# GpSimd's order inside a slot of the local attention: power, carried keys, the rotation sum in two halves, the key's norm

**Profiler page.** One profiled execution on the slowest core, in us unless ns is written; L12 is line 12 of the kernel. 1 busy time (PEld: TensorE's weight loads), 2 busy tenths in 40 slices (PEclk: granted clock), 3 DMA queues, 4 the chain that ended last, 5 costly groups with the idle time before them and its releaser, 6 DMA issues. The chain is left out here.

```text
span 5797.1 us, 142985 instructions
## 1 busy us (share of the span) xinstructions
PE 5247.6 (91%) x46548; PEld 3130.0 (54%) x46548; DVE 4111.8 (71%) x8327; ACT 3595.0 (62%) x10714; POOL 3474.3 (60%) x3696
## 2 busy tenths in 40 slices
PE   7999999999999985899999999899999999999997
PEld 4666566565666652333433433566656666565664
DVE  5888888888888862344434443688888888888885
ACT  4887778777787760022222222587777877777775
POOL 6888778777877751000000000788777777787784
PEclk8999999999999995588977897899999999999998
DMA  2121121212112111000000000212121121211211
GB/s 71 45 58 45 50 50 42 55 45 52 48 42 55 45 31 21 0 1 1 1 1 1 1 1 1 70 44 57 44 53 48 42 56 44 52 49 45 52 45 31
DMA packets 297778, 216.57 MB, mean 37 GB/s; under 512 B 83197, under 2 KB 294681, under 8 KB 296217
## 3 DMA queue, kind: packets, MB, share of 16 engines
q1 hardware_dynamic: 296984, 206.69, 14.1%
HBM read 41.87 MB, written 1.05 MB: 7 GB/s over the span
## 5 line engine op out<-in xcount | busy, mean ns | idle before, releaser
L742 ACT ACTIVATE prob<-ps,nmx,inv 128x96 f32<-128x96 f32 x3072 | 1284.1, 430 | 309.6 <-PE ps L673 266.1
L545 POOL TENSOR_TENSOR rot<-t 128x512 f32<-128x512 f32 x768 | 1026.8, 1337 | 714.8 <-DVE t L820 661.7
L549 POOL TENSOR_TENSOR inv<-ssm,neg_half 128x8 f32<-128x8 f32 x768 | 1415.7, 1843 | 0.0
L828 DVE TENSOR_TENSOR prob<-prob,rec 128x384 f32<-128x384 f32 x768 | 912.8, 1189 | 26.2
L627 PE MATMUL ps<-w_qkv,xs 128*128 128x512 f32 x1536 | 877.4, 654 | 59.0 <-DVE t L820 39.5
L1287 ACT ACTIVATE ptl<-ps_l 128x1024 f32<-128x1024 f32 (+1 forms) x288 | 281.1, 976 | 967.3 <-PE ps_l L1162 733.4
L836 DVE TENSOR_REDUCE mx<-ps 128x4 f32<-128x384 f32 x768 | 424.1, 552 | 377.5 <-PE ps L654 374.8
L673 PE MATMUL ps<-ident,prob 128*96 128x128 f32 x3072 | 475.7, 278 | 214.1 <-DVE prob L828 213.2
L742 ACT ACTIVATION_READ_ACCUMULATOR prob<-ps,nmx,inv 128x1 f32 x3072 | 622.8, 203 | 0.0
L820 DVE TENSOR_TENSOR t<-ps,tab_s 128x256 f32<-128x256 f32 x1536 | 572.0, 414 | 0.0
L735 ACT COPY vt<-ps 128x256 f32<-128x256 f32 x768 | 285.3, 371 | 435.2 <-PE ps L665 424.2
(11 more groups left out here) (201 smaller groups left out, 8635.7 us busy)
## 6 DMA issues: line engine op xcount, KB each, us to landing
vs<-vt SPq DMA_DIRECT2D x768, 96.0 KB, 2.2
vs<-vt SPq DMA_DIRECT2D x768, 64.0 KB, 2.0
vs<-vt SPq DMA_DIRECT2D x768, 32.0 KB, 1.8
xs<-x_a SPq DMA_DIRECT2D x384, 32.0 KB, 1.9
w_qkv<-in_L_ffn_Wqkv SPq DMA_DIRECT2D x48, 256.0 KB, 3.8
w_qkv<-in_L_ffn_Wqkv SPq DMA_DIRECT2D x48, 128.0 KB, 3.4
w_o<-in_L_ffn_Wo SPq DMA_DIRECT2D x12, 512.0 KB, 4.1
w<-in_L_ffn_W SPq DMA_DIRECT2D x12, 341.0 KB
```

The costliest lines, as they stand in the source:

```text
L545: nc.gpsimd.tensor_tensor(rot[:, n % 4], t1[:, n % 2], t2[:, n % 2], ALU.add).then_inc(z["rotated"], 1)
L549: nc.gpsimd.tensor_tensor(inv[:, n % 4], ssm[:, n % 2], neg_half[:, 0:2 * HU], ALU.pow).then_inc(z["inv_ready"], 1)
L742: e = nc.scalar.activation(prob[:, n % 2, h, :], scores[:, h % 2, h // 2, :], ACT.Exp, scale=inv[:, n % 4, h:h + 1], bias=nmx[:, n % 2, h: ...
L828: nc.vector.tensor_tensor(prob[:, n % 2], prob[:, n % 2], rec[:, n % 2].unsqueeze(2).to_broadcast([P, HU, SKEYS]), ALU.mult).then_inc(z["w ...
```

**Old kernel.**

- runs: 5737.72 us median of 3 (5737.62 to 5739.98)
- the profiled execution: 5798.86 us, span 5797.1 us, mean granted clock 0.927
- busy, share of the span: TensorE matmuls 91%, weight loads 54%, VectorE 71%, ScalarE 62%, GpSimd 60%
- granted TensorE clock, 800 to 1200 us: 1.00

**Computes.**

```python
q, k, v = split(x @ Wqkv, 3)                 # 16 heads of 64
q = l2norm(q) * qs;  k = l2norm(k) * ksc
q = q * cos * scale + rotate_half(q) * sin * scale
k = k * cos / scale + rotate_half(k) * sin / scale
sim = einsum(q, k) * 8    # each window of 32 queries sees its own and the previous 32 keys, banded
attn = softmax(sim);  out = (attn @ v).reshape(...) @ Wo
...
x = attn_layer(shift_tokens(x)) + x;  x = ffn_layer(shift_tokens(x)) + x      # six times
```

**Patch.** On GpSimd alone, the pieces of a slot are written in another order: the power first, then the carried keys, then the sum `rot`, in two instructions of 256 columns (the key half, then the query half), then the key's norm. The semaphore `rotated` becomes `rotated_k` and `rotated_q`; the norm waits for the first, VectorE's `t1` (two units later) for the second. The other engines' instructions and their order are as before.

```diff
--- before.py
+++ after.py
@@ -71,7 +71,7 @@
 SEMAPHORES = (
     "const_in consts_ready x_in wq_in_0 wq_in_1 wq_in_2 wq_in_3 wv_in_0 wv_in_1 wv_in_2 wv_in_3 wo_in sc_in wf_in"
 
-    " xs_in_0 xs_in_1 tab_ready qk_ready squared summed clamped inv_ready t1_ready t2_ready rotated k_normed"
+    " xs_in_0 xs_in_1 tab_ready qk_ready squared summed clamped inv_ready t1_ready t2_ready rotated_k rotated_q k_normed"
     " tr_ready tr_read s_ready k_carried maxed negated exped recip_ready weighted pt_ready pt_read v_ready v_read"
     " v_strips_0 v_strips_1 v_strips_2 v_strips_3"
     " o_ready ot_read y_ready x_b_ready"
@@ -538,24 +538,28 @@
                     nc.gpsimd.tensor_tensor(f_rstd[:, :], f_var[:, :], neg_half[:, 0:GT // P], ALU.pow).then_inc(z["pow_ready"], 1)
                 if live(LAG_R):
                     n = (j - LAG_R) % 8
-                    pool.wait_ge(z["t1_ready"], done(LAG_R))
-                    pool.wait_ge(z["t2_ready"], 2 * done(LAG_R))
-                    if had(LAG_R, 4):
-                        pool.wait_ge(z["tr_ready"], done(LAG_R, 4))
-                    nc.gpsimd.tensor_tensor(rot[:, n % 4], t1[:, n % 2], t2[:, n % 2], ALU.add).then_inc(z["rotated"], 1)
                     pool.wait_ge(z["clamped"], done(LAG_R))
                     if had(LAG_R, 4):
                         pool.wait_ge(z["exped"], done(LAG_R, 4))
                     nc.gpsimd.tensor_tensor(inv[:, n % 4], ssm[:, n % 2], neg_half[:, 0:2 * HU], ALU.pow).then_inc(z["inv_ready"], 1)
-                    pool.wait_ge(z["rotated"], done(LAG_R))
-                    pool.wait_ge(z["inv_ready"], done(LAG_R))
-                    kh = rot[:, n % 4, QK // 2:QK].rearrange("p (h d) -> p h d", d=DH)
-                    nc.gpsimd.tensor_tensor(kh, kh, inv[:, n % 4, HU:2 * HU].unsqueeze(2).to_broadcast([P, HU, DH]), ALU.mult).then_inc(z["k_normed"], 1)
                 if live(LAG_S + 1):
                     m = (j - LAG_S - 1) % 8
                     pool.wait_ge(z["s_ready"], done(LAG_S + 1))
                     nc.gpsimd.tensor_tensor(qkt[:, (m + UT) % 8, 2:4, 0:WIN], qkt[:, m, 2:4, P:KEYS],
                                             carry_f[:, 0:1].unsqueeze(2).to_broadcast([P, 2, WIN]), ALU.mult).then_inc(z["k_carried"], 1)
+                if live(LAG_R):
+                    n = (j - LAG_R) % 8
+                    half = {"q": slice(0, QK // 2), "k": slice(QK // 2, QK)}
+                    pool.wait_ge(z["t1_ready"], done(LAG_R))
+                    pool.wait_ge(z["t2_ready"], 2 * done(LAG_R))
+                    if had(LAG_R, 4):
+                        pool.wait_ge(z["tr_ready"], done(LAG_R, 4))
+                    for w in ("k", "q"):
+                        nc.gpsimd.tensor_tensor(rot[:, n % 4, half[w]], t1[:, n % 2, half[w]], t2[:, n % 2, half[w]], ALU.add).then_inc(z["rotated_" + w], 1)
+                    pool.wait_ge(z["rotated_k"], done(LAG_R))
+                    pool.wait_ge(z["inv_ready"], done(LAG_R))
+                    kh = rot[:, n % 4, half["k"]].rearrange("p (h d) -> p h d", d=DH)
+                    nc.gpsimd.tensor_tensor(kh, kh, inv[:, n % 4, HU:2 * HU].unsqueeze(2).to_broadcast([P, HU, DH]), ALU.mult).then_inc(z["k_normed"], 1)
                 if live(0) and j % UT == 1:
                     if had(0, 2):
                         pool.wait_ge(z["t2_ready"], 2 * done(0, 2))
@@ -811,7 +815,7 @@
                     dve.wait_ge(z["squared"], done(LAG_R))
                     dve.wait_ge(z["tab_ready"], 2 * tile_no(L, (j - LAG_R) // UT))
                     if had(LAG_R, 2):
-                        dve.wait_ge(z["rotated"], done(LAG_R, 2))
+                        dve.wait_ge(z["rotated_q"], done(LAG_R, 2))
                     cb = tab_c[:, w // UT].unsqueeze(2).to_broadcast([P, 2, HU, DH])
                     nc.vector.tensor_tensor(heads_qk(t1[:, w % 2]), heads_qk(ps[:, w % 2]), cb, ALU.mult).then_inc(z["t1_ready"], 1)
                     a, b = heads_qk(t2[:, w % 2]), heads_qk(ps[:, w % 2])
```

**Predicted.** It took TensorE's waits for `prob`, blocked by GpSimd's `rot`, as the bound. 2.0 us in slots 8 to 10 plus 1.2 elsewhere made 3.2 a turn, x 48 = 154 us off 5737.7: 5584 us, range 5490 to 5670.

**Effect.** Change in run time: -3.3%.

The changed kernel takes 5557.67 us (median of 4 runs, 5552.7 to 5612.75), the kernel before 5738.85 beside it: 181 us less. The ratio is 0.9667 (95% interval 0.9608 to 0.9726); it is that of the means of the four runs each (5570.2 and 5762.4), and one run of before, 5834.2, raises the second mean. 5584 us was forecast, 154 less. The ratios of the later kernels leave out executions that lie over 1.5% above the fastest of their kernel.

The account below looks back on a forecast made before the run.

Parts of the forecast that it names:

- The cap of 5.1 x 48: TensorE's matmul waits for `prob`, 5.1 us a turn over 48 turns: at most 245 us to win.
- The walk through slots 8 to 10: Step-by-step times from `t2`'s end in slot 8: TensorE gains 2.0 us, all that three waits for `prob` held.
- The half sums: GpSimd's 256-column adds: 0.72 us each, both 1.44 for 1.26, 0.18 more on an engine that waits.
- I take 1.2 of the 3.1: TensorE's other four waits, slots 5, 6, 12 and 13: 1.2 us of their 3.1 a turn won back, by choice.
- This is the main effect: Power and carried keys ahead of `rot` let `prob` through first: from 1.65 to 0.56 us in such a slot.
- rival 2: The port only changes its victim: `nmx` and clamp wait for whole GpSimd instructions; 72 us won, 5666 us; chance 0.17.
- What holds the sum back: On GpSimd, the power waits for ScalarE's exponentials with `rot` queued behind; in slot 9 it runs 3.65 to 5.29 us.
- Rival 3: GpSimd keeps the port through half, half and norm; `nmx` or `prob` waits up to 1.9 us; +115 us, 5853; chance 0.07.
- rival 4: GpSimd's power holds the port for its whole time, `prob` ending at 1.1 for 1.76: some 40 us, 5698; chance 0.05.
- Rival 1: TensorE reaches its own pace, `nmx` and clamp mostly slip through: all 5.1 us a turn back, 5493 us; chance 0.15.
- rival 5: Nothing moves, TensorE's stalls reappear at the exponentials: 5738 us; chance 0.04.
- The price: GpSimd's block of 2.05 us moves under VectorE's `nmx` and clamp; each may wait up to a whole 0.61 to 0.72.

Follow-up runs that it names:

- the run with eight buffers: Eight buffers of `inv` for four, against the changed kernel: 5588.7 us, ratio 0.9648 to before, stacks 10 us less than the change.
- the kernel with quarters: The changed kernel with row maxima in PSUM and the sum in four instructions of 128 columns: 5503.7 us in one execution, stacks 3877.0 us.

**Why the prediction was right.**

*What bounds the kernel.* Right: `prob` stands still while GpSimd reads, and with those reads gone (from under `nmx` too) the stacks lose 245 us. The cap of 5.1 x 48 was not right. A stack's first layer hardly waits. From the first `t2` to the one 64 slots later it took 305 us before and 302.4 with the change, in both stacks. The other five layers took 1755.6 us before and 1664.4 and 1665.4 with the change. So 40 turns carry the gain and not 48.

*The walk through slots 8 to 10.* Each step, forecast and measured: `prob`'s end 1.21 and 1.23; `nmx` 1.72 and 1.73, ahead of the norm by 0.04 in both; next `t2` 4.61 and 4.63; transposes of slot 9 at 5.34 and 5.35, in slot 10 at 10.25 and 10.29 (1751.77). The gain there is 12.28 - 10.29 = 2.0, as forecast.

*The half sums.* 0.72 was taken; 749 ns on average with the waits in it. In slot 8 both lasted 1.73 for the forecast 1.72.

*The two terms that were mis-sized:* "I take 1.2 of the 3.1" for slots 5, 6, 12 and 13, and the 48 turns. From slot 8 to slot 8 a turn went from 86.8 to 82.2 us (`t2` ends at 1820.10 and 1906.93 before, 1741.48 and 1823.72 after), 4.6 less for the 3.2 of the sum. With the 2.0 of slots 8 to 10 as forecast, the rest of the turn gave 2.6. Of these the four waits explain 1.9 (3.1 before, 1.26 after); the other 0.7 stays open. I had `prob` blocked in one slot of each pair. Slots 12 and 13 of the changed kernel:

```profile
1761.61 0.56 DVE L832 TENSOR_TENSOR prob<-prob,rec 128x384 f32<-128x384 f32 x1
...
1767.20 1.12 DVE L832 TENSOR_TENSOR prob<-prob,rec 128x384 f32<-128x384 f32 x1
...
1768.37 0.64 PE L677 MATMUL ps<-ident,prob 128*96 128x128 f32 x4 [1.26 <-DVE prob L832]
```

Only slot 13 is blocked (TensorE waits 1.26 there); slots 5 and 6 are both free. Slot 5, whose `t2` ends at 1807.02:

```profile
1806.05 1.66 POOL L544 TENSOR_TENSOR inv<-ssm,neg_half 128x8 f32<-128x8 f32 x1
...
1807.14 0.56 DVE L832 TENSOR_TENSOR prob<-prob,rec 128x384 f32<-128x384 f32 x1
...
1807.92 1.42 POOL L558 TENSOR_TENSOR rot<-t 128x256 f32<-128x256 f32 x2
```

The power follows the norm of slot 4 directly (1805.48 to 1806.10), without waiting for anything, so that the sum starts 0.9 after `t2` and `prob` is through: it is GpSimd's own queue that keeps the sum back there, and not the exponentials. The two errors pull in opposite directions: 4.6 a turn for 3.2, and 40 turns for 48. The stacks gave 186.5 for 154. That the forecast came this near is in part luck; with 40 turns its own 3.2 would have given 128.

*"This is the main effect", said of the order: wrong.* Alone the order gives 94.6, the halves alone 151.4, both 186.5. They share the same waits, so they don't add up to 246. Without the halves the order hands much of the wait from `prob` to `nmx`, which is the mechanism of rival 2 (priced at 72 us). With the halves rival 2 was missed by 114 us.

*What holds the sum back.* The wait for the exponentials was named first; the run with eight buffers shows that it isn't needed.

*Rival 3* (the port kept through GpSimd's queue) and *rival 4* (the power holds it throughout): rival 3 is excluded for this change by its longest `prob` of 1171 ns, but not as something that the chip never does: the kernel with quarters has it in single places. The rule that VectorE is let in was read from one place, and it held in this kernel. Rival 4 is excluded by `prob` taking 0.56 at 1746.22, inside a power that runs from 1745.31 to 1746.96. *Rival 1* (245 us won) was missed by 59 us in the stacks (245.2 - 186.5), and *rival 5* (nothing moves) by all of the 186.5.

*The price* was seen rightly in kind (the block moves to under `nmx` and the clamp). In size the clamp's 193 ns fit the "150 or more each", and the 94 of `nmx` don't.

**What to carry to other kernels.**

Where VectorE and GpSimd work on SBUF side by side, look for an instruction whose duration has two clusters, and ask what the other engine issued just before it; the idle-time columns show nothing of such a wait. A long GpSimd operation that reads is worth cutting in pieces: VectorE is mostly let in between them even where they are queued back to back. Here that gave 151 us, and moving the operation 95, since that may only choose another victim. Look at the longest instance afterwards, because in a few places VectorE waited for the whole queue. A small operand that goes through PSUM in place of SBUF takes its reader out of the collision, for two changed lines.

**What the runs showed of the hardware.**

- GpSimd's sum (two SBUF inputs, 512 columns, 1.27 us) blocks a VectorE instruction with two SBUF inputs until about 0.15 us before its recorded end (`prob` needs 0.41 us more, of 0.56). GpSimd's fills (603 and 523 ns) don't, nor does its power of 8 columns after its start (`prob` 0.56 and `nmx` 0.16 inside it). The Trainium skill ("SBUF — State Buffer", "Who interferes with whom") says that a VectorE operation with two SBUF inputs contends with a GpSimd operation that reads SBUF and not with one that only writes it; the runs agree, with `prob` at 1.65 and 0.57.
- In the changed kernel and with the halves alone, a VectorE instruction that waits is let in between two queued GpSimd reads (the longest of 768 `prob` take 1.17 and 1.11 us). It is not always so: one `prob` took 2.81 us with quarters, through five GpSimd instructions.
- By the recorded starts, 0.01 to 0.04 us decide who goes first: `nmx` went first with 0.04, the clamp in slot 9 was 0.01 behind and lost 0.46. The `prob` of 2.81 us was 0.12 ahead and lost all the same, so the recorded starts are not a sure guide.
- VectorE's maximum with a constant on 8 columns, one SBUF input, waits as well (0.64 us). The Trainium skill (same page and section) counts `tensor_scalar` among the forms that can contend with GpSimd; the wait at 8 columns agrees, though no run shows which ports it took. `nmx` with one input in PSUM never waits (165 ns at the longest, 732 with both inputs in SBUF).
- The latent attention's stretch took 1462 to 1562 us for the same instructions, with its granted clock at 0.77 and 0.83 in the two compared. In the two executions of before it makes 78 us of difference (they lie 72 apart), and the stacks 3. That it explains the scatter of the other kernels' runs too is likely and not shown, since only profiled executions can be split so.
